# The product of the neighbour matrix and y2 in seven block products instead of one plain product

**Trace summary.** How to read it: one execution, slowest core, us unless ns; L and a number is a source line. 1 busy time by engine, 2 the same in 40 slices (tenths; PEclk the granted TensorE clock), 3 DMA queues, 4 the chain that set the end, 5 groups by cost and what they waited for, 6 DMA issues and landing times.

```text
span 642.0 us, 8883 instructions
## 1 busy us (share of the span) xinstructions
PE 632.3 (98%) x3324; PEld 548.2 (85%) x3324; DVE 320.3 (50%) x492; ACT 152.6 (24%) x254; POOL 232.1 (36%) x214
## 2 busy tenths in 40 slices
PE   7999999999999999999999999999999999999997
PEld 6778777777999999999999888888888888887885
DVE  6863999841344355334402770325576987611111
ACT  5444443331111120120121222121433433100000
POOL 6223775202476668666900357012304022000000
PEclk9999999999999999999999999999999999999999
DMA  8712422132466865666664584544322252011111
GB/s 297 228 39 54 121 67 56 38 101 90 147 221 214 285 237 192 223 223 230 219 221 146 178 303 152 165 150 148 113 82 80 86 163 66 33 66 49 63 49 65
DMA packets 71366, 90.81 MB, mean 141 GB/s; under 512 B 25185, under 2 KB 43627, under 8 KB 71318
## 3 DMA queue, kind: packets, MB, share of 16 engines
q1 hardware_dynamic: 48790, 73.63, 35.1%
q10 hardware_dynamic: 22528, 16.53, 8.2%
HBM read 58.59 MB, written 31.54 MB: 140 GB/s over the span
## 4 chain that ended last, share of the span: by engine, by line
PE 95%; DVE 2%; ACT 1%; issue 0%; POOL 0%; ACTq 0%; POOLq 0%; DVEq 0%
PE PS L1263 30%; PE PS L1226 17%; PE PS L1098 15%; PE PS L1279 14%; PE PS L1234 14%; PE PS L1090 3%; PE PS L1124 1%; PE PS L1152 1%; DVE W L889 1%; DVE HT L872 1%; ACT hbuf L683 0%; PE PS L1178 0%; DVE W L885 0%; DVE HT L880 0%; DVE stats L864 0%
## 5 line engine op out<-in xcount | busy, mean ns | idle before, releaser
L1263 PE MATMUL PS<-right,left 128*128 128x512 f32 x840 | 190.9, 389 | 0.1
L1263 PEld LDWEIGHTS PS<-right,left 128*128 128x128 f32 x840 | 157.6, 188 | 33.2 <-DVE left L1059 0.5
L1098 PE MATMUL PS<-W,HT 128*128 128x512 f32 (+1 forms) x456 | 115.1, 400 | 1.5 <-DVE HT L872 0.9
L1226 PE MATMUL PS<-HT,W_st 128*128 128x416 f32 (+1 forms) x576 | 110.6, 352 | 0.2 <-issue 0.2
L1226 PEld LDWEIGHTS PS<-HT,W_st 128*128 128x128 f32 x576 | 108.3, 188 | 1.6 <-issue 0.7
L631 POOL TENSOR_TENSOR left_sum<-h1T 128x640 f32<-128x640 f32 x24 | 42.2, 1758 | 158.7 <-PE PS L1263 120.1
L1098 PEld LDWEIGHTS PS<-W,HT 128*128 128x128 f32 (+1 forms) x456 | 81.3, 186 | 20.0 <-issue 1.7
L1234 PE MATMUL PS<-AT,y_st 128*128 128x416 f32 (+2 forms) x480 | 92.3, 352 | 0.0
L1234 PEld LDWEIGHTS PS<-AT,y_st 128*128 128x128 f32 (+1 forms) x480 | 90.3, 188 | 0.8
L598 POOL TENSOR_TENSOR prep_sum<-quarters 128x512 f32<-128x512 f32 x40 | 58.1, 1456 | 61.2 <-PE PS L1098 20.5
L1279 PE MATMUL PS<-y_high,AT 128*128 128x512 f32 (+1 forms) x200 | 78.3, 392 | 0.0
(11 more groups left out here) (96 smaller groups left out, 468.8 us busy)
## 6 DMA issues: line engine op xcount, KB each, us to landing
sums_dram<-prep SPq DMA_DIRECT2D x40, 512.0 KB, 2.9
right<-sums_dram SPq DMA_DIRECT2D x40, 512.0 KB, 3.5
y_dram<-y_out ACTq DMA_DIRECT2D x18, 256.0 KB, 2.4
y_st_raw<-y_dram ACTq DMA_DIRECT2D x8, 576.0 KB
s<-x_in SPq DMA_DIRECT2D x18, 256.0 KB
out<-s SPq DMA_DIRECT2D x18, 256.0 KB
xin<-x_in SPq DMA_DIRECT2D x8, 512.0 KB, 12.0
quarters<-ws_in SPq DMA_DIRECT2D x16, 256.0 KB, 4.0
```

What stands on the lines that cost most here:

```text
L1098: ins = nc.tensor.matmul(PS[:r, bank, :], HT[:, a, k, t * P:t * P + r], W[:, k, b, :], start=first and m == 0, stop=last and m == 2)
L1226: ins = nc.tensor.matmul(PS[:, banks[c], 0:w_], W_st[:, a, k, :], HT[:, b, k, o_:o_ + w_], start=k == 0 and m == 0, stop=False)
L1263: ins = nc.tensor.matmul(PS[:, BANKS2[g % 8], :], left[:, k, a, i * P:(i + 1) * P], right[:, KB - 1 - k, b, :], start=k == 0 and j == 0, s ...
```

**Timings so far.**

| | before |
|---|---|
| median of 3 runs | 644.2 us (640.81 to 645.32) |
| the profiled execution's own time | 643.76 us |
| its span in the trace | 642.0 us |
| TensorE busy (matmul) | 632.3 us, 98% |
| VectorE busy | 320.3 us, 50% |
| ScalarE busy | 152.6 us, 24% |
| GpSimd busy | 232.1 us, 36% |
| moved by DMA | 90.81 MB |
| granted TensorE clock | 1.00 |

**Task.**

```python
def _sage_sum(h, src, dst, Ws, Wn, b):
    h_neigh = jax.ops.segment_sum(h[src], dst, num_segments=N_NODES)
    return h @ Ws + h_neigh @ Wn + b

h = jnp.maximum(_layernorm(x, axis=-1), 0.0)
...
    h = _sage_sum(x, src, dst, Ws1, Wn1, b1)
    h = _sage_sum(h, src, dst, Ws2, Wn2, b2)
    return h
...
x = x + _L0_gnn_ref(h, edge_index, L0_gnn_Ws1, L0_gnn_Wn1, L0_gnn_b1, L0_gnn_Ws2, L0_gnn_Wn2, L0_gnn_b2)
```

**Change tried.** The last stage cuts A into 2 x 2 blocks of 640 x 640 and y2 into 2 x 2 blocks of 640 x 512, and forms seven products. Their left factors are three blocks of A and four sums of blocks, their right factors three blocks of y2 and four sums. Products that follow each other in one chain (`A_CHAIN`: 0, 0, 0, 0, 1, 1, 2) go on adding in the same five PSUM banks: what the bank holds after each product is added to one block of s2. So there are 35 additions instead of 20. A's four sums (each 640 x 640) are made by VectorE after each of the first five feature tiles of stage 2, staged in the space of the last two tiles of `h1T`, stored to DRAM by SyncE, and loaded again into a ring of eight chunks. GpSimd makes the four sums of y2's blocks. Each chunk of a right factor is split into high and low by ScalarE and VectorE one product ahead, in one buffer of five chunks; each product's chunks are taken in three parts (0 and 1, 2, 3 and 4). In stage 2 the four quarters of the weights are loaded one at a time, each as soon as it is free, with the order of quarters and sums changed.

```diff
-QUARTERS = ((0, 0), (1, 1), (0, 1), (1, 0))
-SUMS = (1, 3, 6, 4, 7)
+A_LEFT = ((0, 0), 2, 3, (1, 1), 1, 4, (0, 1))
+A_RIGHT = ((0, 0), "rest", "columns", "cross", "row", (1, 1), (1, 0))
+A_TARGET = ((0, 0), (0, 1), (1, 1), (1, 0), (1, 1), (0, 1), (0, 0))
+A_CHAIN = (0, 0, 0, 0, 1, 1, 2)
+A_RING = 8
+A_PARTS = ((0, 1), (2,), (3, 4))
+QUARTERS = ((1, 0), (0, 0), (1, 1), (0, 1))
+SUMS = (4, 7, 1, 6, 3)
...
 # SyncE, stage 2
             def store_sums(part):
                 for i in prepared(part):
+                    batch, n = divmod(i, len(SUMS))
+                    for q in range(len(QUARTERS)):
+                        if max(free_at(q) - 3, 0) == n and batch + 1 < len(BATCHES):
+                            load_quarter(batch + 1, q)
                     sp.wait_ge(prep_lo, i + 1)
                     sp.dma_start(sums_dram[i, :, :, :], prep[:, i % PREP, :, :].bitcast(F32)).then_inc(prep_stored[i % PREP], 16)
-                    if q == LOAD_AT and batch + 1 < len(BATCHES):
-                        load_quarters(batch + 1)
             for part in range(1, PARTS + 1):
                 store_sums(part)
+                j = part // 2
+                if part % 2 and j < MB:
+                    for m in range(4):
+                        sp.wait_ge(a_summed, 4 * j + m + 1)
+                        sp.dma_start(a_dram[m, j, :, :], a_stage[:, m, :]).then_inc(a_saved, 16)
...
 # GpSimd, behind stage 3 (each of the four loops over k in range(MB), waits left out here)
+                nc.gpsimd.tensor_tensor(y2_row[:, k, :], result("y", 0, 1, k), result("y", 0, 0, k), ALU.subtract)
+                nc.gpsimd.tensor_tensor(y2_rest[:, k, :], result("y", 1, 1, k), y2_row[:, k, :], ALU.subtract)
+                nc.gpsimd.tensor_tensor(a_right_sum[:, k, LO, :], result("y", 1, 1, k), result("y", 0, 1, k),
+                nc.gpsimd.tensor_tensor(a_right_sum[:, k, LO, :], result("y", 1, 0, k), y2_rest[:, k, :],
...
 # ScalarE
+            for q in range(A_STEPS):
+                p, k = divmod(q, MB)
+                wait_a_step(act, q - MB)
...
+                nc.scalar.activation(a_right[:, k, HI, :], y2_factor(p, k), ACT.Copy).then_inc(a_right_hi, 1)
...
 # VectorE, stage 2
+            def sums_of_a(k):
+
+                dve.wait_ge(a_saved, 16 * 4 * k)
+                nc.vector.tensor_tensor(a_stage[:, 0, :], a_block(1, 0, k), a_block(1, 1, k), ALU.add).then_inc(a_summed, 1)
+                dve.wait_ge(a_summed, 4 * k + 1)
+                nc.vector.tensor_tensor(a_stage[:, 1, :], a_stage[:, 0, :], a_block(0, 0, k), ALU.subtract).then_inc(a_summed, 1)
+                nc.vector.tensor_tensor(a_stage[:, 2, :], a_block(0, 0, k), a_block(1, 0, k), ALU.subtract).then_inc(a_summed, 1)
+                dve.wait_ge(a_summed, 4 * k + 2)
+                nc.vector.tensor_tensor(a_stage[:, 3, :], a_block(0, 1, k), a_stage[:, 1, :], ALU.subtract).then_inc(a_summed, 1)
...
+                if j < MB:
+                    sums_of_a(j)
                 prepare_high(2 * j + 1)
...
 # VectorE, last stage
+            def add_product(p):
+
+                row, col = A_TARGET[p]
+                for i in range(MB):
...
+                    dve.wait_ge(tile_done, PARTIALS + p * MB + i + 1)
+                    nc.vector.tensor_tensor(c, c, PS[:r, BANKS2[a_position(p, i) % 8], :], ALU.add).then_inc(dve_evicted, 1)
...
+            for q in range(A_STEPS):
+                p, k = divmod(q, MB)
+                if q == MB:
+                    evict(len(SEQUENCE) - 1, range(MB))
+                if p and k == A_PARTS[-1][0]:
+                    add_product(p - 1)
+                dve.wait_ge(a_right_hi, q + 1)
+                nc.vector.tensor_tensor(a_right[:, k, LO, :], y2_factor(p, k), a_right[:, k, HI, :].bitcast(F32),
+                                        ALU.subtract).then_inc(a_right_lo, 1)
+            add_product(len(A_LEFT) - 1)
...
 # TensorE
-            def neighbours(half, t, dt):
-                g = PARTIALS + half * NT + t
-                bank_free(g)
-                for s in range(NT):
...
+            def neighbour_products(p, dt):
+
+                first = p == 0 or A_CHAIN[p] != A_CHAIN[p - 1]
+                for chunks in A_PARTS:
+                    for k in chunks:
+                        if (p, k) in A_SUMS:
+                            li = A_SUMS.index((p, k))
+                            pe.wait_ge(a_left_in[li % A_RING], 16 * (li // A_RING + 1))
+                        pe.wait_ge(a_right_lo, p * MB + k + 1)
+                    for i in range(MB):
+                        if chunks[0] == 0:
+                            a_bank_free(p, i)
+                        for k in chunks:
...
+                            for part in (HI, LO):
+                                ins = nc.tensor.matmul(PS[:, BANKS2[a_position(p, i) % 8], :], factor.bitcast(dt),
+                                                       a_right[:, k, part, :].bitcast(dt), start=first and k == 0 and part == HI,
+                                                       stop=k == MB - 1 and part == LO, skip_group_check=True)
+                        if chunks == A_PARTS[-1]:
+                            ins.then_inc(tile_done, 1)
```

More of the change, by code:

```diff
@@ L67 @@
 PREP = 5
-QUARTERS = ((0, 0), (1, 1), (0, 1), (1, 0))
-SUMS = (1, 3, 6, 4, 7)
+A_LEFT = ((0, 0), 2, 3, (1, 1), 1, 4, (0, 1))
+A_RIGHT = ((0, 0), "rest", "columns", "cross", "row", (1, 1), (1, 0))
+A_TARGET = ((0, 0), (0, 1), (1, 1), (1, 0), (1, 1), (0, 1), (0, 0))
+A_CHAIN = (0, 0, 0, 0, 1, 1, 2)
+A_STEPS = len(A_LEFT) * MB
+A_SUMS = tuple((p, k) for p in range(len(A_LEFT)) if isinstance(A_LEFT[p], int) for k in range(MB))
+A_RING = 8
+A_PARTS = ((0, 1), (2,), (3, 4))
+QUARTERS = ((1, 0), (0, 0), (1, 1), (0, 1))
+SUMS = (4, 7, 1, 6, 3)
 BATCHES = tuple((what, k) for what in ("s", "y") for k in range(KB))
@@ L72 @@
 PARTS = 2 * (KF - 1) - 1
-LOAD_AT = 2
 def new_left(p):
@@ L112, in prepared, with free_at @@
     return [i for i in range(NSUMS) if 1 + i * PARTS // NSUMS == part]
+def free_at(q):
+    return max(i for i, m in enumerate(SUMS) if QUARTERS[q] in RIGHT[m][:2]) + 1
 def evictions():
@@ L139, in writes_of, with a_position, a_evicted @@
     return found
+def a_position(p, i):
+    return PARTIALS + A_CHAIN[p] * MB + i
+def a_evicted(p, i):
+    return evicted("DVE", PARTIALS - 1) + p * MB + i + 1
 def up(size):
@@ L231, in gnn_kernel @@
     y1_dram = nc.dram_tensor("y1_dram", (N, D), F32, kind="Internal").ap()
+    a_dram = nc.dram_tensor("a_dram", (4, MB, P, ROWS2), F32, kind="Internal").ap()
     sums_dram = nc.dram_tensor("sums_dram", (NSUMS, P, 2, HALF), F32, kind="Internal").ap()
@@ L312, in gnn_kernel @@
         y2 = at("y2", [P, NT, D], F32, NT * D * 4)
-        y2_low = at("y2_low", [P, NT, D], F32R, NT * D * 4)
-        y2_high = at("y2_high", [P, 2, NT, HALF], F32R, R0)
+        a_stage = at("a_stage", [P, 4, ROWS2], F32, R0 + (KF - 2) * NPAD * 4)
+        a_right = at("a_right", [P, MB, 2, HALF], F32R, R0)
+        a_right_sum = at("a_right_sum", [P, MB, 2, HALF], F32, R0)
+        a_left = at("a_left", [P, A_RING, ROWS2], F32R, R0 + KB * NPAD * 4)
+        y2_row = at("y2_row", [P, MB, HALF], F32, ST0 + 2 * HALF * 4)
+        y2_rest = at("y2_rest", [P, MB, HALF], F32, ST0 + 2 * D * 4 + 2 * NPAD * 4 - 2 * HALF * 4)
+        assert 2 * HALF + MB * HALF <= 2 * D + 2 * NPAD - 2 * HALF and MB * 2 * HALF <= KB * NPAD and A_RING * ROWS2 <= KB * NPAD
         assert 2 * NT * D <= 2 * KF * NPAD
@@ L370, in gnn_kernel @@
         x2_in = [sem(f"x2_in_{half}") for half in range(2)]; x2_biased = [sem(f"x2_biased_{half}") for half in range(2)]
-        y2_hi = sem("y2_hi"); y2_lo = sem("y2_lo"); out_ready = sem("out_ready"); out_saved = sem("out_saved")
+        a_summed = sem("a_summed"); a_saved = sem("a_saved"); a_left_in = [sem(f"a_left_in_{i}") for i in range(A_RING)]
+        a_right_summed = sem("a_right_summed"); a_right_hi = sem("a_right_hi"); a_right_lo = sem("a_right_lo")
+        a_step_done = sem("a_step_done"); out_saved = sem("out_saved")
         BR1, Y1_BANKS = 6, 2
@@ L391, in wait_step, with wait_a_step, a_block, wait_y2 @@
                 engine.wait_ge(step_done, p * (KB - 1) + k + 1)
+        def wait_a_step(engine, q):
+            p, k = divmod(q, MB)
+            if q < 0:
+                engine.wait_ge(left_lo, left_number(len(SEQUENCE) - 1, KB - 1) + 1)
+            elif k in A_PARTS[-1]:
+                engine.wait_ge(tile_done, PARTIALS + (p + 1) * MB)
+            else:
+                engine.wait_ge(a_step_done, p * A_PARTS[-1][0] + (2 if k in A_PARTS[0] else 3))
+        def a_block(row, col, k):
+            return AT[:, col * MB + k, row * ROWS2:(row + 1) * ROWS2].bitcast(F32)
+        def wait_y2(engine, row, col, i):
+            engine.wait_ge(dve_evicted, writes_of("y", row, col, i)[-1][2])
+        def y2_factor(p, k):
+            what = A_RIGHT[p]
+            if isinstance(what, tuple):
+                return result("y", *what, k)
```

(116 more changed lines are left out.)

1 line of the change is left out of this document (removed).

**Outcome.** New time over old: 0.9844, so faster.

The changed kernel takes 634.44 us (median of 4 runs, 633.84 to 635.23), the kernel before 644.76 us beside it. The ratio is 0.9844 with a 95% interval of 0.9819 to 0.9868, so the change saves 1.6%, about 10 us. The profiled execution took 634.33 us, with a span of 632.5 us.

A forecast was written before the change was run, and what follows sets the result against it. The prediction took TensorE to bound the kernel in the last stage. Its terms summed as 644.2 - 11.5 + 1 + 0.5 + 0.5 = 634.7 us, range 631.5 to 640.5.

The forecast's parts named there:

- The matmuls: Last stage: seven products need 350 matmuls, 50 fewer at 0.230 us each, taking 11.5 us off the path.
- Stalls in the last stage: Last stage: right factors made one after another and late additions to a wanted bank, allowed 1 us.
- The tail: After the last matmul: the last five output tiles stored at 0.9 instead of 4.6 us spacing, 0.5 us more.
- Stage 2: VectorE's 20 sums, near 0.8 us each, beside idle times of 2.43 and 3.01 us; transfers may delay y_st, 0.5 us.
- The rival in which the stores of A's sums fall on the loads of y_st: Stage 2 stalls 2 us in five feature tiles, GpSimd's sums 2 us late in three products: about 646 us; no separate chance.

**Why the prediction was right.**

The prediction was 634.7 us, within 631.5 to 640.5; the changed kernel takes 634.44 us. The sum came out, but its terms did not all, and they missed in both directions. The forecast was 9.5 us less than before. The two profiles differ by the same 9.5 us, made up of -12.4 us in the last stage, +1.2 us behind it, -0.9 and +0.2 us in stages 2 and 3, and +2.4 us ahead of stage 2, which the forecast did not have. That the errors cancel so well is luck.

The main cause is the count of matmuls. The last stage issues 350 instead of 400, TensorE never idles in it, and it takes 79.41 instead of 91.83 us. With eight block products, 400 matmuls in the same blocks and with the same stage 2, the stage takes 90.68 us and the kernel 644.17 us: 11.27 us for 50 matmuls, at the same 0.227 us each.

- The matmuls (predicted -11.5 us at 0.230 us each) gave -12.4 us. The 0.230 us was a mean over two paces. Full tiles start 0.227 us apart; behind the pair of matmuls of only 98 rows eleven start 0.233 us apart. Seven products of full blocks lose 50 matmuls (11.3 us) and the slow pace too: with the last chunk taken in full rows in the kernel before, the last stage fell from 91.83 to 90.80 us.
- Stalls in the last stage (predicted 1 us) were 0.0 us in the trace. The mechanism is there, with 0.3 us to spare where a product's first bank is wanted again.
- The tail, the time behind the last matmul (predicted +0.5 us, from five stores 0.9 us apart) was +1.24 us. The cause was mis-named: the eight products end on five stores 0.9 us apart as well, and their tail is 3.69 us against 3.51 us before. The changed kernel ends on a full tile. With that last store cut to 98 rows the tail fell from 4.75 to 3.88 us in the trace (one profile; the medians, 634.31 and 634.44 us, don't show it).
- Stage 2 (A's sums fit into VectorE's idle time, transfers may cost 0.5 us) is the step that failed in its reason. The 20 sums took 1.02 us each in the changed kernel, not 0.8 us. And the step took two idle times of VectorE, 2.43 and 3.01 us, as free, though the first was a wait for GpSimd's sum, inside a chain that reaches TensorE. With the sums of A alone the kernel before became 4 us slower (649.15 us, ratio 1.0064), with 2.7 us of TensorE waits for W_st and y_st, the split weights and the split y1 of a feature tile. The prediction gave the singly loaded quarters no part in the sum, and alone they have none (644.32 us, ratio 0.9989). But without them the changed kernel takes 639.87 us, 5.4 us more, with 5.0 us of TensorE waits in stage 2 and a stretch of 3.4 us at half clock behind one of them. They make A's sums affordable: VectorE's wait for GpSimd's sums was 35.4 us before, 53.8 us with A's sums alone, 8.2 us in the changed kernel and 50.8 us in it without the single loads. So the step's figure was near only because another part of the change, which it left out, paid its bill.
- The rival in which the stores of A's sums fall on the loads of y_st (2 us in five feature tiles) and GpSimd's sums run late (2 us in three products) was added up wrongly: its 16 us give about 649 us, not 646 us. Its second half did not come. Its first is real but small. The changed kernel in its timeline, load to low part to matmul:

```profile
283.12 0.38 ACTq L821 DMA_DIRECT2D y_st_raw<-y_dram  x1
...
292.38 1.17 ACT L869 ACTIVATE y_st<-y_st_raw 128x1152 fp32r<-128x1152 f32 x1 [5.93 <-DMA y_st_raw<-y_dram]
...
295.06 1.39 DVE L1118 TENSOR_TENSOR y_st<-y_st_raw,y_st 98x128 fp32r<-98x128 f32 x1
...
296.58 1.12 PE L1341 MATMUL PS<-AT,y_st 128*128 128x416 f32 x5
```

The low part ends at 296.45 us and the matmul starts at 296.58 us: hardly any time is left. In two other profiles of the same stage 2 TensorE waited for y_st, 0.2 us in one and 2.0 us in the other, where a load took 11 us. The Trainium skill, DMA: Bandwidth & Descriptors, "Issuing engines are not separate DMA queues", says that transfers run on the same 16 engines and interleave, whichever engine issued them. The traces agree: ScalarE's load and SyncE's stores are issued on different queues, and the load of this feature tile, from its issue to the first instruction that reads it, took 9.3 us here (283.12 to 292.38 us), 6.3 us in the kernel before (280.75 to 287.08 us) and 5.0 us in the one with only the single loads of the quarters (282.18 to 287.22 us), both without stores of A's sums.

Two differences are left. Stage 2 starts 2.37 us later in the changed kernel's profile, at 157.68 against 155.31 us. This is spread between profiles at least in large part: two kernels whose stage 1 is that of before started stage 2 at 156.70 and 156.74 us, and two whose stage 1 is the changed kernel's at 156.02 and 158.35 us. And stage 2 is 0.9 us shorter, which the single loads of the quarters alone did not do. All of it lies behind 296.58 us, where TensorE's matmuls followed one another at a faster pace: each of the last two feature tiles takes 24.65 us, each of those ahead 25.03 us. What sets that pace stays open (last section).

**What to carry to other kernels.**

A product of 2 x 2 blocks in seven instead of eight products pays by its count of matmuls, if what it adds elsewhere stays off the engine that bounds the kernel; here 50 matmuls of 400 gave 11.27 us. Idle time of an engine that works in program order is not free when it is a wait for another engine inside a chain: find out what the wait is for, and whether work that is put there delays what stands behind it. Two parts of a change can be worth nothing and less than nothing when tried alone, and be needed together; judge the support (here the earlier loads) beside the work that it supports. A short wait of TensorE can also cost clock behind it (1.4 us behind a wait of 2.0 us here). Where TensorE is full, the count of matmuls at the pace of full tiles gives the gain, and a mean over mixed tiles mis-sizes it.

**What the runs showed of the hardware.**

A matmul that sums over 98 rows instead of 128 slows those behind it. Its own weight load takes 0.19 us like a full one, but eleven matmuls from the first of such a pair on start 0.233 instead of 0.227 us apart; with 30 rows of zeros added the last stage is 1.03 us shorter (91.83 to 90.80 us).

The granted clock fell to 0.50 (1.2 GHz) for 3.4 us right behind a TensorE wait of 2.0 us, in the changed kernel with the quarters loaded four at a time. Behind waits of 1.65 us (the kernel before with A's sums alone) and 1.73 us (the changed kernel with its last store cut) it stayed at 1.00.

The same VectorE instruction can take more than three times as long beside GpSimd. Single casts of 128 x 512 took from 409 to 1514 ns in the kernel before; their mean was 985 ns there, 666 ns with the single loads of the quarters alone and 1257 ns with A's sums alone. In the kernel with the quarters four at a time two casts took 0.75 us together at 225.51 us, where GpSimd stood idle, and one took 1.50 us at 296.90 us beside a GpSimd instruction that began at 296.83 us. Not every overlap shows it: at 301.96 us a cast took 0.41 us beside GpSimd, and it was GpSimd's sum that stretched, to 1.67 us. The Trainium skill, GPSIMD Engine Reference, "1. Specifications", says that GpSimd shares its SBUF interfaces with VectorE and contends with VectorE instructions that have two SBUF inputs or run in a two-port mode. The traces agree in kind: y_st's low part, with two inputs in SBUF, took 1.36 us at 293.78 us in the changed kernel, where GpSimd idled for a part of it, and 2.45 us at 298.32 us in the one with the quarters four at a time, where a GpSimd subtraction of the same time stretched to 2.38 us.

Stage 2's matmuls ran at two paces under a granted clock of 1.00 in the rows. The chain of the changed kernel shows both, 60 matmuls of the same form each (start us, length us):

```profile
271.71 11.38 PE PS L1341 x60
...
346.08 11.21 PE PS L1341 x60
```

The kernel before had only the slower pace. The eight-product kernel had the faster one first and the slower one from 293.21 us on, the kernel with its last store cut the same from 270.92 us on, and the changed kernel with the quarters four at a time had the faster one from 302.09 us on, as the changed kernel from 296.58 us. In all four the change comes at the first matmul on y_st of a feature tile, where TensorE had waited for its low part (0.24, 0.27 and 1.27 us) or, in the changed kernel, just got it (0.13 us). But with A's sums alone waits of 1.65 and 1.03 us changed nothing. So where it changes goes with the moment at which the matmuls start again; what sets the pace stays open.
